# A fourth routing group, two reorderings and unread matrix products in TensorE's waits, in a graph attention plus mixture-of-experts kernel

## The chip, the cores and the metric

One core of one Trainium2 chip. The metric is the device time of the kernel in microseconds (us); where a median is given it is over several executions.

## The reference, cut to what matters

A graph attention layer over 2048 tokens of width 512 (16 heads), then eight experts with a capacity of 256 tokens each. The change lies between the two: the end of the attention layer, the router, and the seats that tokens get.

```python
x = x + _L0_gnn_ref(_layernorm(x), adj, W_seq, a1, a2, W_out, b_out)   # ends in hidden @ W_out + b_out, then elu
x = x + _L0_ffn_ref(_layernorm(x)[None], router_w, w1, w2)[0]
...
logits = x_flat @ router_w
probs = jax.nn.softmax(logits, axis=-1)
expert_idx = jnp.argmax(probs, axis=-1)
gate = jnp.take_along_axis(probs, expert_idx[:, None], axis=1)[:, 0]
onehot = jax.nn.one_hot(expert_idx, E, dtype=jnp.float32)
pos_all = jnp.cumsum(onehot, axis=0) - 1.0
pos = jnp.take_along_axis(pos_all, expert_idx[:, None], axis=1)[:, 0]
keep = (pos < C)
expert_in = expert_in.at[expert_idx, pos_c].add(x_flat * keep[:, None])
hidden = jax.nn.gelu(jnp.einsum('ecd,edf->ecf', expert_in, w1))
expert_out = jnp.einsum('ecf,efd->ecd', hidden, w2)
y = expert_out[expert_idx, pos_c] * (gate * keep)[:, None]
```

A token's seat in its expert depends on all earlier tokens that chose the same expert, and a token past the capacity is dropped.

## The kernel before, in words

The 2048 tokens are 16 tiles of 128 (T = 16). Five engines each run an instruction list of their own in program order, and semaphores order them among each other. There is no planner: the order on each engine is written out by hand.

The stage before the experts is a loop over the tiles, on all engines at once, software-pipelined. For tile t:

- VectorE forms the normalised heads (heads_of, L837) and TensorE transposes them (turn_heads); ScalarE and VectorE evacuate them as a high and a low part (headT_hi, headT_lo).
- TensorE multiplies by W_out in three products per block (project, L1102).
- VectorE adds the bias (biased), takes the positive part onto x (rectified), and after ScalarE's exp adds the rest (residual).
- ScalarE writes the row and its sum (row, L559), VectorE the negative mean (mean_of), ScalarE the centred row (centre) and its sum of squares (square).
- TensorE transposes the centred row (turn_rows, into bank 4 + t % 2), ScalarE evacuates it (rowT, L573), TensorE multiplies by the router (route, L1111, fp32), VectorE reads the logits (logit, one iteration or two later).

Routing is done in groups of tiles, GROUPS (L121), before the change 0 to 7, 8 to 12 and 13 to 15. For each group g:

- VectorE: variances(g), choose(g) (the one-hot of the best expert), scale_gaps(g), seat(g) and gate(g). In the loop the calls stand behind a fixed iteration t.
- GpSimd: the power -0.5 of the variances (L466). scale_gaps(g) waits for it: `dve.wait_ge(dev_ready, g + 2)`.
- TensorE: count(g) (L1128), small bf16 products that count the tokens of each expert ahead of each token; seat(g) waits for it.
- ScalarE: gap_exps(g); gate(g) waits for it.
- GpSimd, when both seat(g) and gate(g) are done: one indirect DMA per tile (L470) which scatters the tile's rows to the slots in DRAM.

GpSimd's list is one loop over t: at the first tile of a group the powers named in a tuple, then the wait for the group's seats, then the scatters one by one:

```python
for later in ((0,), (1, 2), ())[g]:
    pool.wait_ge(var_ready, later + 2)
    pool.tensor_tensor(newton[1][:, GROUPS[later]], ..., ALU.pow).then_inc(dev_ready, 1)
pool.wait_ge(slots_ready, 2 * (g + 1))
```

When all 16 scatters have landed, SP loads the slots of the experts (load_slots), VectorE scales them (norm_slots), TensorE transposes them (turn_slots), ScalarE and VectorE make high and low parts, and TensorE runs the experts one after the other: w1 product, gelu, w2 product, each in three fp32r products. SP's queue holds, in this order, the stores of the token rows (each waits for its row), three loads of w2 of expert 0, and the slot loads.

Of the kernel before, what the change touches and what calls it, by code (L numbers as in the profile page):

```python
# [46 lines left out]
P = 128  # L47
# [55 lines left out]
def gnn_moe(nc, x, adj, W_seq, a1, a2, W_out, b_out, router_w, w1, w2, out):  # L103
# [5 lines left out]
    T = N // P  # L109
# [8 lines left out]
    ROW = D + 4  # L118
    ACT_TILES = [j for j in range(T) if j not in DVE_TILES]
    ROW_LOADS = 4  # L120
    GROUPS = (slice(0, 8), slice(8, 13), slice(13, T))  # L121
    XB = 4
    NT, NM = 11, 8
    assert len(ACT_TILES) % NT == 0 and T % NM == 0
# [4 lines left out]
    with ExitStack() as ctx:  # L129
# [26 lines left out]
        ident = at(0, "ident", [P, P], F32)  # L156
# [276 lines left out]
        @block.gpsimd  # L433
        def _(pool):
            pool.memset(ident[:], 0.0).then_inc(pool_step, 1)
            pool.memset(ones_b[:], 1.0).then_inc(consts, 1)
            pool.memset(ones[:], 1.0).then_inc(consts, 1)
            pool.memset(slot_init[:], 0.0).then_inc(pool_step, 1)
            pool.wait_ge(pool_step, 2)
            pool.affine_select(out=ident[:], in_=ident[:], compare_op=ALU.not_equal, fill=1.0, base=0,  # L440
                               pattern=[[-1, P]], channel_multiplier=1).then_inc(consts, 1)
            pool.memset(slot_init[:].bitcast(I32)[:, D + 1:D + 2], OFF).then_inc(consts, 1)
            pool.wait_ge(consts, 3)
            pool.tensor_copy(ident_b[:], ident[:]).then_inc(consts, 1)

            pool.affine_select(out=earlier_b[:], in_=ones_b[:], compare_op=ALU.is_gt, fill=0.0, base=0,
                               pattern=[[1, P]], channel_multiplier=-1).then_inc(consts, 1)
            pool.iota(first8_i[:], pattern=[[-C, E]], base=E * C, channel_multiplier=0).then_inc(consts, 1)
            pool.memset(minus_one[:], -1.0).then_inc(consts, 1)
            pool.memset(half_power[:], -0.5).then_inc(powers, 1)  # L450

            pool.wait_ge(wseq_in, 16)
            pool.wait_ge(a_in, 48)
            for i in range(2, 4):
                times_a(pool, i).then_inc(wa_products, 1)

            pool.wait_ge(rows_in[0], 16)
            pool.iota(rows[:].bitcast(I32)[:, :, D + 1], pattern=[[P, T]], base=0, channel_multiplier=1).then_inc(token_number, 1)
            pool.wait_ge(token_number, 1)
            pool.wait_ge(powers, 1)  # L460
            for t in range(T):
                for g, s in enumerate(GROUPS):
                    if t == s.start:
                        for later in ((0,), (1, 2), ())[g]:
                            pool.wait_ge(var_ready, later + 2)
                            pool.tensor_tensor(newton[1][:, GROUPS[later]], newton[0][:, GROUPS[later]], half_power[:, GROUPS[later]],  # L466
                                               ALU.pow).then_inc(dev_ready, 1)
                        pool.wait_ge(slots_ready, 2 * (g + 1))
                        pool.wait_ge(row_ready, s.stop)
                pool.indirect_dma_start(slots_dram, bass.IndirectOffsetOnAxis(slot_i[:, t:t + 1], 0), rows[:, t, :], None,  # L470
                                        bounds_check=E * C - 1, oob_is_err=False).then_inc(scattered, 16)

            pool.wait_ge(x1_out, 16 * T)
            for e in range(E):
                for c in range(CT):
                    n = e * CT + c
                    pool.wait_ge(y_ready, n + 1)
                    pool.indirect_dma_start(out, bass.IndirectOffsetOnAxis(slot_rows[n % (2 * CT)][:].bitcast(U32)[:, D + 1:D + 2], 0),
                                            y[c][:], None, bounds_check=N - 1, oob_is_err=False).then_inc(y_out[c], 16)
            for c in range(CT):  # L480
                pool.wait_ge(y_out[c], 16 * E)
# [3 lines left out]
        def _(act):  # L485
# [63 lines left out]
            def headT_hi(t):  # L549
                act.wait_ge(heads_turned, t + 1)  # L550
                wait(act, proj_product, t - 1)
                act.activation(headsT_hi[t % 2][:].rearrange("p a b -> p (a b)"), ps[:, t % 2, :], ACT.Copy).then_inc(headsT_hi_ready, 1)
# [6 lines left out]
            def row(t):  # L559
                act.wait_ge(x1_ready, t + 1)  # L560
                act.activation(rows[:, t, 0:D], x1[t % 2][:], ACT.Identity, bias=minus_one[:, 0:1],
                               accum_out=row_sum[:, t:t + 1]).then_inc(row_ready, 1)
# [15 lines left out]
            def gap_exps(g):  # L578
                act.wait_ge(top_gap, g + 1)
                act.activation(gap_exp[:, GROUPS[g], :], gap[:, GROUPS[g], :], ACT.Exp).then_inc(top_exp, 1)  # L580

# [6 lines left out]
            for t in range(T):  # L588
                exp(t)
                if t + 2 < T:  # L590
                    headT_hi(t + 2)
                row(t)
                if t > 0:
                    rowT(t - 1)
                centre(t)
                square(t)
                if t == 10:
                    gap_exps(0)
            gap_exps(1)
            rowT(T - 1)  # L600
            gap_exps(2)

            def turn_slots(e, k):
                for c in range(CT):
# [32 lines left out]
        def _(dve):  # L637
# [227 lines left out]
            def residual(t):  # L865
                dve.wait_ge(ez_ready, t + 1)
                dve.wait_ge(rectified_ready, t + 1)
                dve.scalar_tensor_tensor(out=x1[t % 2][:], in0=ez[t % 2][:], scalar=1.0, in1=x1[t % 2][:],  # L868
                                         op0=ALU.min, op1=ALU.add).then_inc(x1_ready, 1)
# [28 lines left out]
            def scale_gaps(g):  # L898
                s = GROUPS[g]
                a, r, b = newton[0][:, s], newton[1][:, s], rstd[:, s]  # L900
                dve.wait_ge(dev_ready, g + 2)
                steps.done(dve.tensor_tensor(b, r, r, ALU.mult))
                steps.done(dve.scalar_tensor_tensor(out=b, in0=b, scalar=-0.5, in1=a, op0=ALU.mult, op1=ALU.mult))
                steps.done(dve.scalar_tensor_tensor(out=rows[:, s, D + 3], in0=b, scalar=1.5, in1=r, op0=ALU.add, op1=ALU.mult))
                dve.tensor_tensor(gap[:, s, :], gap[:, s, :], each(rows[:, :, D + 3], s), ALU.mult).then_inc(top_gap, 1)
# [29 lines left out]
            for t in range(T + 2):  # L935
                if t < T:
                    biased(t)
                    rectified(t)
                if t >= 2:
                    logit(t - 2)  # L940
                if t < T:
                    residual(t)
                if t + 2 < T:
                    headT_lo(t + 2)
                if t < T:
                    mean_of(t)
                if t + 3 < T:
                    heads_of(t + 3)
                if t == 9:
                    variances(0)  # L950
                    choose(0)
                if t == 10:
                    scale_gaps(0)
                if t == 11:
                    seat(0)
                    gate(0)
                if t == 14:
                    variances(1)
                    choose(1)
                if t == 15:  # L960
                    scale_gaps(1)
                if t == 16:
                    seat(1)
                    gate(1)
                    variances(2)
            choose(2)
            scale_gaps(2)
            seat(2)
            gate(2)

            def norm_slots(e, k):
                dve.wait_ge(slot_in[k], (e // 2 + 1) * 16 * CT if isinstance(e, int) else (e - k) * 8 * CT + 16 * CT)
# [51 lines left out]
        def _(pe):  # L1024
            pe.wait_ge(consts, 8)

            def turn(dst_bank, src, ready):
                for d in range(DK):
                    ins = pe.transpose(ps[:, dst_bank, d * P:(d + 1) * P], src[:, d * P:(d + 1) * P], ident[:])  # L1029
                ins.then_inc(ready, 1)  # L1030

            def product(dst, a_hi, a_lo, b_hi, b_lo, first, last):
                for n, (a, b) in enumerate(((a_hi, b_hi), (a_hi, b_lo), (a_lo, b_hi))):
# [111 lines left out]
            for t in range(T + 2):  # L1145
                if t < T:
                    project(t)
                if t >= 2:
                    route(t - 2)
                if t + 2 < T:  # L1150
                    turn_heads(t + 2)
                if 1 <= t <= T:
                    turn_rows(t - 1)
                if t == 10:
                    count(0)
                if t == 15:
                    count(1)
            count(2)

            def turn_slots(e):  # L1160
                for c in range(CT):
# [34 lines left out]
                        ins.then_inc(w2_used, 1)  # L1196
            pe.wait_ge(slots_ready, 2 * len(GROUPS))
            turn_slots(0)
            expert(0, 0, True)
            expert(1, 1, True)  # L1200
            with pe.Fori(1, E // 2 - 1) as i:
# [26 lines left out]
```

## Time and profile before

| | |
|---|---|
| median of 3 runs | 984.54 us (983.82 to 986.72) |
| profiled execution, its time | 985.49 us |
| profiled execution, its span | 983.8 us |
| mean granted TensorE clock | 0.967 of full |
| TensorE busy | 909.3 us, 92% of the span |
| VectorE, ScalarE busy | 723.0 and 683.0 us |
| GpSimd busy | 44.9 us |

The span is what the trace covers; the profiled execution's own time is 1.7 us more. The attention heads fill the span to 500 us, the token loop runs from there to about 590 us, the experts from about 602 us to the end. Rows of the timeline give start, duration, engine, line and operation; in square brackets stands the idle time before it and what ended it. A granted clock of 1.00 is 2.4 GHz, 0.50 is 1.2 GHz.

### The profile page before, as it was taken

To read this page: it belongs to the slowest core of one execution; us is meant where nothing else is said; L and a number is where in the kernel's file an instruction comes from. 1 tells how busy PE (TensorE), PEld (TensorE's weight loads), DVE (VectorE), ACT (ScalarE), POOL (GpSimd) and SP (SyncE) were. 2 spreads that over 40 slices of the span, in tenths; PEclk is the share of its full clock that TensorE was granted. 3 is DMA by queue.
4 is the path that set the end of the run, shared out by engine and by line. 5 is a ranking of instruction groups with operands and counts; after the bars stand their busy time and mean duration, and the time that the engine had idled before them with its cause. 6 is when DMAs were issued, how large, how long until landed. Compare 5 with 4: busy or idle time off the path is not lost.

```text
span 983.8 us, 27661 instructions
## 1 busy us (share of the span) xinstructions
PE 909.3 (92%) x11768; PEld 858.3 (87%) x11768; DVE 723.0 (73%) x1032; ACT 683.0 (69%) x657; POOL 44.9 (5%) x59
## 2 busy tenths in 40 slices
PE   1899389999999999999989974999999999999996
PEld 1899389999999999999978864989989898989895
DVE  6996698999999999999858865738374655555450
ACT  4796598999999999999928765827364544536360
POOL 3000000000000000000000051000000000000000
PEclk9999699999999999999989986999999999999999
DMA  7687211111111111112056164566656465656510
GB/s 269 233 301 268 91 45 45 46 45 46 45 45 45 45 46 45 45 45 99 3 220 236 60 224 152 183 209 206 212 189 237 175 217 191 229 171 222 189 38 13
DMA packets 54195, 133.50 MB, mean 136 GB/s; under 512 B 3890, under 2 KB 3890, under 8 KB 49984
## 3 DMA queue, kind: packets, MB, share of 16 engines
q1 hardware_dynamic: 51536, 124.25, 36.9%
q0 software_dynamic: 2560, 7.75, 2.0%
q8 instruction: 84, 1.38, 0.6%
q14 instruction: 15, 0.12, 0.0%
HBM read 115.69 MB, written 16.97 MB: 135 GB/s over the span
## 4 chain that ended last, share of the span: by engine, by line
PE 87%; DVE 5%; DMA 2%; issue 2%; ACT 1%; POOL 1%; SPq 0%; DVEq 0%; POOLq 0%; ACTq 0%
PE ps L1034 45%; PE ps L1092 24%; PE ps L1096 14%; PE ps L1029 2%; PE ps L1049 1%; DMA a_row<-s1T_dram 1%; PE ps L1115 1%; DVE w_times_a L334 1%; DVE w_score L671 1%; DMA router_sb<-in_L_ffn_router_w_dram 1%; POOL slots_dram L470 0%; DVE x L868 0%; DVE z L855 0%; DVE x L862 0%; PE ps L1072 0%
## 5 line engine op out<-in xcount | busy, mean ns | idle before, releaser
L1092 PE MATMUL ps<-tables,mask 128*128 128x132 f16 x4096 | 377.6, 222 | 15.9 <-DVE mask L810 10.8
L1092 PEld LDWEIGHTS ps<-tables,mask 128*128 128x128 fp8e4 x4096 | 374.6, 99 | 18.5 <-issue 18.1
L1096 PE MATMUL ps<-tables,adjT 128*128 128x66 f16 x4096 | 377.1, 197 | 0.0
L1096 PEld LDWEIGHTS ps<-tables,adjT 128*128 128x128 fp8e4 x4096 | 373.7, 98 | 0.0
L535 ACT ACTIVATE relu<-a_row,steep_now 128x2048 fp8e4<-128x2048 f32 x176 | 334.8, 1989 | 4.7 <-DMA a_row<-s1T_dram 4.7
L980 DVE TENSOR_TENSOR w_lo<-w_raw,w_hi 128x2048 fp32r<-128x2048 f32 x64 | 144.6, 2288 | 42.6 <-ACT w_hi L584 34.7
L614 ACT ACTIVATE h_raw<-ps 128x512 f32<-128x512 f32 x64 | 38.3, 598 | 164.5 <-PE ps L1034 164.5
L1034 PE MATMUL ps<-xT_hi,w_hi 128*128 128x256 f32 x512 | 145.5, 284 | 1.4 <-DVE xT_lo L986 1.4
L1034 PE MATMUL ps<-xT_hi,w_lo 128*128 128x256 f32 x512 | 146.1, 285 | 0.0
L1034 PE MATMUL ps<-xT_lo,w_hi 128*128 128x256 f32 x512 | 145.4, 284 | 0.0
L810 DVE TENSOR_TENSOR mask<-relu,adjT 128x512 int32<-128x512 int32 x176 | 119.1, 684 | 5.6 <-ACT relu L535 3.9
L584 ACT ACTIVATE w_hi<-w_raw 128x2048 fp32r<-128x2048 f32 x64 | 120.1, 1925 | 0.0
L794 DVE TENSOR_SCALAR above<-a_row,neg_b 128x2048 uint8<-128x2048 f32 x80 | 102.4, 1280 | 0.0
L1034 PE MATMUL ps<-w_hi,h_hi 128*128 128x512 f32 x256 | 101.6, 397 | 0.0
L1034 PE MATMUL ps<-w_hi,h_lo 128*128 128x512 f32 x256 | 101.1, 395 | 0.0
L1034 PE MATMUL ps<-w_lo,h_hi 128*128 128x512 f32 x256 | 101.0, 395 | 0.0
L1034 PEld LDWEIGHTS ps<-xT_hi,w_hi 128*128 128x128 f32 x512 | 97.7, 191 | 2.1 <-DVE xT_lo L986 1.8
L1034 PEld LDWEIGHTS ps<-xT_lo,w_hi 128*128 128x128 f32 x512 | 97.4, 190 | 0.3
L1034 PEld LDWEIGHTS ps<-xT_hi,w_lo 128*128 128x128 f32 x512 | 97.3, 190 | 0.0
L1006 DVE SCALAR_TENSOR_TENSOR y<-ps,slot_rows 128x512 f32<-128x512 f32 x16 | 11.4, 748 | 86.0 <-PE ps L1034 86.0
L993 DVE TENSOR_TENSOR h_lo<-h_raw,h_hi 128x512 fp32r<-128x512 f32 x64 | 44.1, 689 | 41.5 <-ACT h_hi L614 40.8
L1034 PEld LDWEIGHTS ps<-w_hi,h_lo 128*128 128x128 f32 x256 | 48.2, 188 | 11.3
(159 smaller groups left out, 1172.0 us busy)
## 6 DMA issues: line engine op xcount, KB each, us to landing
w_raw<-in_L_ffn_w_dram SPq DMA_DIRECT2D x64, 1024.0 KB, 5.2
adj_in<-in_adj_dram SPq DMA_DIRECT2D x16, 1024.0 KB, 4.9
a_row<-s1T_dram SPq DMA_DIRECT2D x16, 1024.0 KB, 4.6
slots_dram<-slot_init SPq DMA_DIRECT2D x1, 4128.0 KB, 17.1
slot_rows<-slots_dram SPq DMA_DIRECT2D x16, 258.0 KB, 2.9
x_in<-in_x_dram SPq DMA_DIRECT2D x16, 256.0 KB, 4.9
rows<-in_x_dram SPq DMA_DIRECT2D x4, 1024.0 KB, 8.7
out_dram<-rows SPq DMA_DIRECT2D x16, 256.0 KB
```

The lines of the kernel that those rows point to most:

```text
L535: act.activation(relus[n % NT][:], a_row[k][:], ACT.Relu, scale=STEEP, bias=steep_now[:, k, j:j + 1], saturate=False).then_inc(relu_ready, 1)
L584: act.activation(hi[:], raw[:], ACT.Copy).then_inc(w_hi_ready, 1)
L614: ins = act.activation(dst[:, 2 * g:2 * g + 2, :].rearrange("p a b -> p (a b)"), ps[:, g % 4, :], ACT.Gelu_apprx_tanh)
L794: dve.tensor_scalar(above[d][:], a_row[k][:], neg_b[:, bass.ds(h, 1), j:j + 1].rearrange("p o q -> p (o q)"), EDGE, ALU.is_gt, ALU.mult).t ...
L810: dve.tensor_tensor(masks[j % NM][:].bitcast(I32), source[:].bitcast(I32), adjT[:, j, :].bitcast(I32), ALU.bitwise_and).then_inc(mask_read ...
L980: dve.tensor_tensor(lo[:], raw[:], hi[:].bitcast(F32), ALU.subtract).then_inc(w_ready, 1)
L993: dve.tensor_tensor(h_lo[:, pair, :], h_raw[:, pair, :], h_hi[:, pair, :].bitcast(F32), ALU.subtract).then_inc(h_ready, 1)
L1006: dve.scalar_tensor_tensor(out=y[c][:], in0=ps[:, 4 + c, :], scalar=r[:, D:D + 1], in1=r[:, 0:D], op0=ALU.mult, op1=ALU.add).then_inc(y_re ...
L1029: ins = pe.transpose(ps[:, dst_bank, d * P:(d + 1) * P], src[:, d * P:(d + 1) * P], ident[:])
L1034: ins = pe.matmul(dst, a, b, start=first and n == 0, stop=last and n == 2, skip_group_check=True)
L1092: ins = pe.matmul(node_ps[:, n, 0:2 * VC], masks[j % NM][:, cols].bitcast(F8), tb[:, j, 0:2 * VC], start=(j == 0 and n % 2 == 0), stop=Fal ...
L1096: ins = pe.matmul(node_ps[:, n, 0:2 * VC].rearrange("p (b c) -> p b c", b=2)[:, :, DC:VC], adjT[:, j, cols].bitcast(F8), tb[:, j, 2 * VC:3 ...
```

## The change

Routing goes in four groups in place of three; GpSimd's powers, VectorE's group calls, ScalarE's gap_exps and TensorE's counts are placed anew; rowT(14) goes ahead of row(15) on ScalarE. A new function keep_awake issues fp32 products of the identity with itself into PSUM bank 0, which nobody reads; it is called at six places of TensorE's list: (5) behind turn_rows(14), (5) behind route(14), (3) behind count(2), (6) behind route(15), (40) behind count(3) and (4) behind the first expert's turn_slots.

```diff
-    GROUPS = (slice(0, 8), slice(8, 13), slice(13, T))
+    GROUPS = (slice(0, 8), slice(8, 11), slice(11, 14), slice(14, T))
...
-                        for later in ((0,), (1, 2), ())[g]:
+                        for later in ((0,), (1,), (2, 3), ())[g]:
...
+                if t == T - 1:
+                    rowT(t - 1)
                 row(t)
-                if t > 0:
+                if 0 < t < T - 1:
                     rowT(t - 1)
                 centre(t)
                 square(t)
                 if t == 10:
                     gap_exps(0)
-            gap_exps(1)
+                if t == 13:
+                    gap_exps(1)
             rowT(T - 1)
             gap_exps(2)
+            gap_exps(3)
...
+                if t == 14:
+                    gate(1)
                 if t + 2 < T:
                     headT_lo(t + 2)
...
-                if t == 14:
+                if t == 12:
                     variances(1)
                     choose(1)
+                if t == 13:
+                    scale_gaps(1)
+                    seat(1)
                 if t == 15:
-                    scale_gaps(1)
+                    variances(2)
+                    choose(2)
                 if t == 16:
-                    seat(1)
-                    gate(1)
-                    variances(2)
-            choose(2)
-            scale_gaps(2)
-            seat(2)
-            gate(2)
+                    variances(3)
+                    scale_gaps(2)
+                    seat(2)
+                    gate(2)
+            choose(3)
+            scale_gaps(3)
+            seat(3)
+            gate(3)
...
+            def keep_awake(times):
+                for n in range(times):
+                    pe.matmul(ps[:, 0, 0:P], ident[:], ident[:], start=True, stop=True)
+
...
                     turn_heads(t + 2)
+                if t == T:
+                    keep_awake(5)
                 if 1 <= t <= T:
                     turn_rows(t - 1)
+                if t == T - 1:
+                    keep_awake(5)
                 if t == 10:
                     count(0)
-                if t == 15:
+                if t == 13:
                     count(1)
-            count(2)
+                if t == T:
+                    count(2)
+                    keep_awake(3)
+            keep_awake(6)
+            count(3)
+            keep_awake(40)
...
             turn_slots(0)
+            keep_awake(4)
             expert(0, 0, True)
```

The added lines of gate(1) stand in VectorE's loop between residual(t) and headT_lo.

## Rows read from the trace of the kernel before

**Rows 1.** The page: chain that ended last, shares of the span by engine.
```profile
PE 87%; DVE 5%; DMA 2%; issue 2%; ACT 1%; POOL 1%; SPq 0%; DVEq 0%; POOLq 0%; ACTq 0%
```

**Rows 2.** The same chain in order of time: start us, us, what.
```profile
570.97 2.76 PE ps L1034 x12
...
595.13 3.03 DMA slots_dram<-rows,slot_i
...
602.35 1.96 PE ps L1029 x8
...
605.70 24.50 PE ps L1034 x192
```

**Rows 3.** Timeline of GpSimd, 545 to 612 us.
```profile
566.45 1.43 POOL L470 DMA_INDIRECT slots_dram<-rows,slot_i  x1 [10.38 <-DVE rows L923]
...
576.32 0.97 POOL L470 DMA_INDIRECT slots_dram<-rows,slot_i  x1 [0.30 <-issue]
577.38 1.25 POOL L466 TENSOR_TENSOR newton<-newton,half_power 128x5 f32<-128x5 f32 x1
585.10 0.85 POOL L466 TENSOR_TENSOR newton<-newton,half_power 128x3 f32<-128x3 f32 x1 [6.48 <-DVE newton L896]
586.13 1.04 POOL L470 DMA_INDIRECT slots_dram<-rows,slot_i  x1 [0.17 <-issue]
...
595.13 0.97 POOL L470 DMA_INDIRECT slots_dram<-rows,slot_i  x1 [0.30 <-issue]
```

**Rows 4.** Timeline of VectorE, 545 to 612 us.
```profile
565.27 0.21 DVE L923 RECIPROCAL rows<-rt 128x8 f32<-128x8 f32 x1
...
568.83 0.69 DVE L842 TENSOR_TENSOR heads<-hid,rden 128x512 f32<-128x512 f32 x1
...
573.75 0.69 DVE L855 TENSOR_TENSOR z<-ps,bout_bc 128x512 f32<-128x512 f32 x1 [1.07 <-PE ps L1034]
...
575.27 0.69 DVE L868 SCALAR_TENSOR_TENSOR x<-ez,x 128x512 f32<-128x512 f32 x1
...
584.89 0.13 DVE L896 TENSOR_SCALAR newton<-row_sq 128x3 f32<-128x3 f32 x1
...
587.37 0.18 DVE L885 TENSOR_REDUCE rt<-logits 128x3 f32<-128x24 f32 x1
...
588.33 0.15 DVE L902 TENSOR_TENSOR rstd<-newton 128x3 f32<-128x3 f32 x1
...
589.10 0.18 DVE L911 TENSOR_TENSOR rt<-ps,oh_b 128x24 f32<-128x24 f32 x1
...
589.88 0.17 DVE L922 TENSOR_REDUCE rt<-rt 128x3 f32<-128x24 f32 x1
```

**Rows 5.** Timeline of TensorE's products, 560 to 612 us.
```profile
577.59 0.95 PE L1115 MATMUL ps<-router_sb,xn2T 128*128 128x8 f32 x8
...
578.90 0.44 PE L1136 MATMUL ps<-oh_b,ones_b 128*128 128x40 bf16 x12
581.75 1.88 PE L1115 MATMUL ps<-router_sb,xn2T 128*128 128x8 f32 x8 [2.41 <-ACT xn2T L576]
583.48 1.09 PE L1029 MATMUL ps<-ident,xn 128*128 128x128 f32 x4
...
588.52 0.54 PE L1136 MATMUL ps<-oh_b,ones_b 128*128 128x24 bf16 x15
```

**Rows 6.** Timeline of ScalarE, 560 to 612 us.
```profile
576.72 0.58 ACT L576 ACTIVATE xn2T<-ps 128x512 f32<-128x512 f32 x1
577.20 0.71 ACT L567 ACTIVATE xn<-rows 128x512 f32<-128x512 f32 x1
```

**Rows 7.** Slices of 1 us: slice, its length, TensorE busy (records), granted clock, DMA share, GB/s.
```profile
509.00:510.00 1.00, 1.00 (x4) 0.51 1.04 399
...
581.00:582.00 1.00, 0.25 (x2) 0.83 0.00 0
...
608.00:609.00 1.00, 1.00 (x6) 0.52 0.00 0
```

## Prediction

> **What bounds the kernel now.** I read three views in this order. First the chain of work by engine [rows 1]: 87% of the span is TensorE, so only its time, or a wait of TensorE, is worth anything. Then the chain in order of time [rows 2]: from 605.70 to 976 us it is expert products back to back with slot transposes between, which this change does not touch. Ahead of it lies the one long hole that the change can reach: TensorE's count of the last routing group ends at 589.06 [rows 5] and its next work, the transposes of the first expert's slots, starts at 602.35. What is to be seen in rows 2 is that the hole is one serial tail behind the last scatter: 3.03 us landing, then the slot load, VectorE's scaling of the slots, transposes. So the first question is when the last scatter is issued. The third view, the timelines, answers it. On GpSimd [rows 3] eight scatters (tiles 8 to 15) run without a pause from 586.13 to 595.13, 9.00/7 = 1.286 us apart; they start right behind the power of group 2, which waited for the variances of tile 15. The second question is the clock: TensorE is idle from 579.34 and the granted clock falls two thirds into the slice 581 to 582, and is back at full only at 608.96, 3.3 us after the expert began [rows 7].
>
> **Part 1, the groups and GpSimd's queue.** Groups become tiles 0-7, 8-10, 11-13, 14-15. VectorE's work is moved, not saved: a three-tile group costs 0.96 us of choosing, 0.77 of scaling, 0.78 of seating and 0.39 of gate [rows 4], with 0.07 for the variances. A fourth group adds about 2.9 us of VectorE work and one more power (0.85), most of it in waits.
>
> Iteration 12 of the token loop ends its heads at 569.44 [rows 4] and now also runs variances(1) and choose(1): 1.03, so iteration 13 starts at 570.5. TensorE's count(1) (11 small products, after 578.90's twelve in 0.44 [rows 5]) delays project(14) by 0.4, which VectorE does not wait for. Iteration 13's bias to residual takes 2.1 (573.75 to the end of 575.27's row [rows 4]), row sum and mean_of 1.0 more (ScalarE's row starts as the residual ends and takes 0.72, the accumulator read comes behind): 573.65. Now comes scale_gaps(1), which needs the power of group 1. That power stands in GpSimd's queue behind the eight scatters of group 0. These start only after gate(0) at iteration 11, which nothing moves: 566.45, the eighth ends at 577.29, and a power follows at 577.38 [rows 3]. With three columns it takes 0.85, ready at 578.3. In the kernel before this was harmless, because scale_gaps(1) came at 581.32. Now **VectorE stands still from 573.65 to 578.3, 4.65 us**, and all of tiles 14 and 15 is queued behind it.
>
> From there: scaling and seat(1) to 579.8. Iteration 14: bias to residual ends 2.1 later, 581.95; gate(1) ends 582.35. GpSimd goes on about 0.17 after what releases it: the power at 585.10 came 0.08 after the variances of 584.89 ended, the scatter at 586.13 came 0.18 after that power. The very first scatter came 0.97 after its gate (565.27 + 0.21 to 566.45); I take that for a cost of the first one and keep it as upper bound, +0.8 once [rows 3, 4]. Scatters of tiles 8, 9, 10 run 582.5 to 586.4, during time in which GpSimd idled before. If row(14) starts 582.08, rowT(13) starts 582.80 and reaches TensorE at 583.43.
>
> TensorE in this schedule: rowT(12) comes behind row(13), at 573.5, route(12) at 574.1, turn_rows(13) to 575.4, project(15) 2.76 more [rows 2], 578.2. Then it has nothing until 583.43: 5.2 us idle, and no unread product stands in that wait. An idle stretch of 2.3 us took the clock away before [rows 7], so route(13) runs at 1.2 GHz: 1.73 us from start to the next operation, against 0.81 [rows 5]. Then turn_rows(14), 0.9: 586.1.
>
> **Part 2, the unread products.** Each is a full fp32 product of 128x128 by 128 columns, which this trace does not have. Nearest rows: the router's fp32 products, two records each with 8 columns, take 0.81/4 = 0.20 us at full clock and 1.73/4 = 0.43 at half [rows 5]; two fp32 transposes, the same columns, take 0.45 at half [rows 5] and so 0.23 at full. I take 0.23 and 0.45, as the column count is that of the transposes; the bounds are 0.20 and, if weights and columns do not overlap, 0.43 at full clock. The Trainium skill, "FP8 and Floating Point Precision", section TensorE Precision Notes, says that true FP32 takes four passes through the array; 4 x 128 columns at 2.4 GHz would be 0.21 us, and the forty at the end 8.5 us in place of 9.2.
>
> keep_awake(5) after turn_rows(14) ends at 586.1 + 5 x 0.45 = 588.3. It stands ahead of route(14), whose input is there by 586.9: a wait of 1.4 us put on the path. TensorE is now busy from 583.43 on; the clock has come back 3.3 us after the start (608.96) and as late as 7 us after it (509.98, busy from 502.95) [rows 7]. I take 588, in between and nearer the unbroken case. route(14) ends 589.1; second keep_awake(5), 1.15, to 590.25; turn_rows(15) to 590.7; count(2), 14 small products, to 591.2.
>
> The Trainium skill, "TensorE: Matmul & The Clock Gate", section Step-by-step, says that matrix products stay in program order and only weight loads are pulled ahead. That speaks against these products: none can be skipped when real work becomes ready. By it the two fives cost their 3.4 us in full, as the sum above has them; could they be passed over, the last scatter would come about 2 us sooner.
>
> **Part 3, rowT(14) ahead of row(15).** On ScalarE rowT holds the engine 0.48, centre 0.71 [rows 6]. rowT(14) now waits for turn_rows(14) on the slow TensorE and starts at 586.3, so row(15) starts at 586.8 though its residual is there at 586.2: 0.55 late, mean_of(15) at 587.65. That delays variances(2) and choose(2) to 588.7, still hidden behind route(14). If route were not held, the swap would gain about the same 0.5. At nothing, then; its cover is keep_awake(5).
>
> **End of routing.** VectorE: logit(14) 589.25, variances(3), scale_gaps(2) to 590.2 (its power, 587.9 to 588.75, is ready). seat(2) needs count(2): 591.4 to 592.2, gate(2) 592.55. Scatter 11 is issued at 592.7. Tiles 14 and 15: logit(15) at 592.9, then 0.9 + 0.77, count(3) by 594.7, seat and gate by 596.1, ahead of GpSimd's turn for tile 14 (592.7 + 3 x 1.286 = 596.6). So five scatters in a row, the last at 592.7 + 4 x 1.286 = 597.85, against 595.13: **+2.7 us**. The stores of rows 14 and 15 and, behind them in SP's queue, the three w2 loads go later with row(15), by some 6 us; ScalarE's w1 copies, behind its last gap_exps, go later too. I put both at nothing: the tail of landing, slot load and transposes covers the copies, and w2 is wanted only behind the first half of the first expert. Without that cover they would cost up to those 6 us.
>
> **What the clock gives back.** keep_awake(40) runs 594.7 to about 603.9; the slots' transposes would start at 602.35 + 2.7 = 605.05, 1.15 us later, less than the 2.3 after which the clock fell. So eight transposes take 0.95 instead of 1.96 [rows 2], a gain of 1.0, and the first expert products, 3.3 us of them at half clock (605.70 to 608.96) [rows 2, 7], need half of that; I take 1.4 and not 1.6, because the first product's start-up does not shrink. keep_awake(4), 0.92, fits in the 1.4 us in which TensorE waits for the low parts. **-2.4 us.**
>
> Sum: +2.7 - 2.4 = +0.3. The profiled execution took 985.49 (span 983.8); that makes 985.8. The median of the three runs is 0.95 lower, 984.54 plus 0.3 is 984.8. I name 985.3, between the two.
>
> **Rivals.**
> A, slower: the clock gain is lost. If the forty products end early (602.7 at 0.20 each) or the tail is longer (0.8 if the first-use cost returns), TensorE idles 2.3 us or more before 605.05 and drops back. Price 2.4, so +2.7: 988.2; with the late clock (TensorE at full only at 590.4, +1.0) 989.2. For it: 1.15 of idle is only half of what sufficed before. Against: 40 products at 0.23.
> B, slower: forty products overrun. It decides from (605.05 - 594.7)/40 = 0.26 us per product. At 0.43 they end at 611.9: 6.9 more, 992.7. Against it: the transposes' 0.23 already contains a weight load for each.
> C, a little faster: the clock never falls in the 5.2 us. route(13) then ends at 584.2, the fives cost 1.15 each, gate(2) is at 590.5, last scatter 595.8: +0.7 - 2.4 = -1.7, 983.8.
> D, clearly faster: VectorE does not stand still, because the eight scatters are out by 573.7. Then tile 14 is routed near 583.7, gate(2) near 585, gate(3) near 590.5, last scatter 591.8: -3.3 - 2.4 = -5.7, 979.8. Against it: 1.286 us per scatter in all sixteen rows and a fixed start. A milder form covers what I have priced too high.
>
> **Chances.** Forecast (between -0.8 and +1.5) 0.47; A 0.24; B 0.07; C 0.12; D 0.10. The range 982.3 to 989.2 leaves out B and most of D; the likeliest case alone spans 984 to 987. What a measurement of this kernel can tell from no change is 0.3%, 3.0 us. Faster than that: D, 0.10. Slower: most of A with its late clock, and B, with a little of the forecast's tail: 0.28. Within: 0.62.
>
> **What the profile after would show.** VectorE idle before the scaling of group 1, released by GpSimd's power at about 578.3, 4 to 5 us long. TensorE idle about 578.2 to 583.4, its granted clock 0.5 somewhere from 580 to 588. Scatters in runs of 8, 3 and 5 on GpSimd, the last issued near 597.8. Unread products about 0.23 us each, ending near 604, and the first expert's products 0.118 apart from the start. Wrong would make me: a power that overtakes scatters, a product dearer than 0.26, or a clock that falls between the forty and the transposes.

## The result, and the profile after

The change makes the kernel slower by a quarter of a per cent: 988.56 us (median of 20 runs, 986.56 to 989.91) against 986.24 (20 runs, 983.82 to 988.07), ratio 1.0024 with a 95% interval of 1.0017 to 1.0031. That is +2.3 us. The likeliest case of the prediction was +0.3, at 985.3; the measured time lies near the upper end of its range, 982.3 to 989.2, and the change inside "within 0.3%", on the slow side.

The profiled execution of the changed kernel took 988.06, its span is 986.3, 2.5 more than before. 0.5 of that was there before the routing began (ScalarE's last evacuation of the heads starts at 500.01 against 499.50), ahead of anything that the change touches. The rest is in the stretch that the change touches. First the chain in order of time, to be held against [rows 2] (start us, us, what):

```profile
583.35 1.88 PE ps L1130 x8
585.22 0.95 PE ps L1040 x4
586.17 2.13 PE ps L1045 x10
588.30 1.51 PE ps L1130 x8
589.81 2.33 PE ps L1045 x10
592.14 0.75 PE ps L1040 x4
...
600.43 2.51 DMA slots_dram<-rows,slot_i
603.34 3.00 DMA slot_rows<-slots_dram
606.37 0.56 DVE slot_xn L987
607.06 0.64 PE ps L1040 x4
...
609.70 23.05 PE ps L1049 x192
632.75 0.87 PE ps L1040 x8
```

L1045 is keep_awake: the two fives stand in the chain, 2.13 and 2.33 us, between the last routes and the count that seat(2) waits for. The last scatter is issued at 600.43 and not 595.13; the expert's first product comes at 609.70 and not 605.70; the first expert's w1 half takes 23.05 and not 24.50. The four steps are:

| step | before | after | difference |
|---|---|---|---|
| heads' end to last scatter | 499.50 to 595.13 | 500.01 to 600.43 | +4.8 |
| last scatter to first slot transposes | 7.22 | 6.63 | -0.6 |
| transposes to first expert product | 3.35 | 2.64 | -0.7 |
| w1 half of the first expert | 24.50 | 23.05 | -1.45 |
| sum | | | +2.05 |

GpSimd after, for [rows 3], and VectorE's two waits, for [rows 4]:

```profile
576.32 0.97 POOL L470 DMA_INDIRECT slots_dram<-rows,slot_i  x1 [0.30 <-issue]
577.31 0.91 POOL L466 TENSOR_TENSOR newton<-newton,half_power 128x3 f32<-128x3 f32 x1
583.10 1.04 POOL L470 DMA_INDIRECT slots_dram<-rows,slot_i  x1 [4.88 <-DVE rows L927]
...
590.17 0.70 POOL L466 TENSOR_TENSOR newton<-newton,half_power 128x2 f32<-128x2 f32 x1 [1.43 <-DVE newton L900]
595.27 1.04 POOL L470 DMA_INDIRECT slots_dram<-rows,slot_i  x1 [4.41 <-DVE rows L927]
```

```profile
578.25 0.16 DVE L906 TENSOR_TENSOR rstd<-newton 128x3 f32<-128x3 f32 x1 [4.00 <-POOL newton L466]
...
582.09 0.18 DVE L927 RECIPROCAL rows<-rt 128x3 f32<-128x3 f32 x1
...
593.26 0.18 DVE L915 TENSOR_TENSOR rt<-ps,oh_b 128x24 f32<-128x24 f32 x1 [2.47 <-PE ps L1151]
...
594.26 0.18 DVE L927 RECIPROCAL rows<-rt 128x3 f32<-128x3 f32 x1
```

The seventh scatter takes 0.97 us in the changed kernel (575.05) and took 1.44 before:

```profile
574.58 1.44 POOL L470 DMA_INDIRECT slots_dram<-rows,slot_i  x1 [0.30 <-issue]
```

So the eighth starts at 576.32 in both kernels, though the first one started 0.5 later in the changed one.

The square brackets are what is to be read: 4.00 us of VectorE, ended by GpSimd's power (L466) that stood behind the eighth scatter, and 2.47 us ended by TensorE's count (L1151). TensorE itself, and its granted clock in slices of 1 us, for [rows 5, 7]:

```profile
583.35 1.88 PE L1130 MATMUL ps<-router_sb,xn2T 128*128 128x8 f32 x8 [4.44 <-ACT xn2T L576]
...
596.57 9.18 PE L1045 MATMUL ps<-ident 128*128 128x128 f32 x80
607.06 1.06 PE L1040 MATMUL ps<-ident,slot_xn 128*128 128x128 f32 x8 [1.31 <-DVE slot_xn L987]
```

```profile
582.00:583.00 1.00, 0.00 (x0) 0.71 0.06 16
...
591.00:592.00 1.00, 1.00 (x7) 0.50 1.06 414
592.00:593.00 1.00, 1.00 (x16) 0.67 1.05 403
```

TensorE waits 4.44 us for route(13), the clock falls at 582.4 and comes back only at 592.7. The forty products are 80 records in 9.18 us, 0.23 each.

SP's queue issues the three loads of w2, 1 MB each. First before, then after:

```profile
581.97 1.58 SPq L389 DMA_DIRECT2D w_raw<-in_L_ffn_w_dram  x3
```

```profile
588.26 1.56 SPq L389 DMA_DIRECT2D w_raw<-in_L_ffn_w_dram  x3
```

### The profile page after: what moved, and what is told of

Its sections match the earlier page's. It is cut to its first block, busy times and chain, and to the rows that moved or that the text cites. A ratio compares the mean times of both kernels' runs of the same rounds, so it can differ in the third digit from the quotient of the medians.

```text
span 986.3 us, 27958 instructions
## 1 busy us (share of the span) xinstructions
PE 924.6 (94%) x11906; PEld 873.3 (89%) x11906; DVE 725.3 (74%) x1049; ACT 683.2 (69%) x658; POOL 45.1 (5%) x60
## 4 chain that ended last, share of the span: by engine, by line
PE 86%; DVE 6%; DMA 2%; issue 2%; ACT 2%; POOL 1%; SPq 0%; DVEq 0%; POOLq 0%; ACTq 0%
PE ps L1049 45%; PE ps L1107 23%; PE ps L1111 13%; PE ps L1040 2%; PE ps L1064 1%; ACT relu L535 1%; DMA a_row<-s1T_dram 1%; PE ps L1130 1%; POOL slots_dram L470 1%; DVE w_times_a L334 1%; DMA router_sb<-in_L_ffn_router_w_dram 1%; DVE w_score L675 1%; PE ps L1045 0%; DVE heads L846 0%; PE ps L1087 0%
```

## The experiments

Each experiment has two readings. One is the median against the kernel before, with its interval. The other comes from its profile and leaves out chance earlier in the kernel: the time from the first scatter of all (tile 0) to the last scatter's issue, to its landing (SP's slot load or the DMA row), and to the first transposes of expert 1, behind which all kernels are alike (353.3 to 353.6 us from there to the end in every profile). The second reading is one execution each, and the two readings of a change differ by up to 1.6 us.

| kernel | median | ratio (95%) | to last issue | landing of the last | to expert 1's transposes |
|---|---|---|---|---|---|
| before | 986.24 | 1 | 28.7 | 3.0 | 63.75 |
| changed | 988.56 | 1.0024 (1.0017, 1.0031) | 33.5 | 2.5 | 65.8 |
| groups_alone | 990.14 | 1.0039 (1.0025, 1.0052) | 29.8 | 5.3 | 68.0 |
| products_alone | 985.37 | 0.9990 (0.9981, 0.9999) | 28.7 | 4.3 | 64.5 |
| products_alone_56 | 983.69 | 0.9978 (0.9969, 0.9988) | 28.7 | 4.1 | 62.6 |
| old_row_order | 988.11 | 1.0022 (1.0014, 1.0031) | 31.5 | 4.85 | 66.1 |
| products_in_gap | 987.88 | 1.0016 (1.0007, 1.0025) | 29.5 | 5.4 | 65.5 |
| early_power | 983.43 | 0.9971 (0.9962, 0.9980) | 25.5 | 6.1 | 62.5 |
| early_power_62 | 983.09 | 0.9974 (0.9964, 0.9984) | 25.5 | 5.6 | 61.0 |
| w2_behind_slots | 978.54 | 0.9927 (0.9913, 0.9941) | 25.5 | 2.5 | 57.95 |
| changed_w2_behind_slots | 986.53 | 1.0008 (0.9997, 1.0020) | 31.8 | 2.5 | 64.0 |
| three_groups_w2_behind_slots | 984.28 | 0.9978 (0.9966, 0.9989) | 28.5 | 2.55 | 61.7 |
| no_small_products | 981.85 | 0.9959 (0.9945, 0.9973) | 25.5 | 2.8 | 60.3 |
| no_small_products_36 | 979.71 | 0.9940 (0.9927, 0.9954) | 25.5 | 2.75 | 58.2 |

The kernel before ran again beside each set (medians 985.65 to 986.27), and each ratio is against those runs. The unread products change nothing that is computed, in any of these.

**Groups without products.** All six keep_awake calls are taken out of the changed kernel.

```diff
-                if t == T:
-                    keep_awake(5)
...
-            keep_awake(40)
...
-            keep_awake(4)
```

> The changed kernel without any unread product. Theory (VectorE's 4.0 us wait for the power of group 1 makes the loss, the products in route's way add to it, the warm clock gives 2.2 back): the two fives gone take 3.0 us off the seat of group 2 (590.2 for 593.26), the last scatter is issued at 597.4 instead of 600.43, the clock's 2.2 us are lost, so 0.8 us below the changed kernel: 987.7, +1.5 over the kernel before; VectorE's wait of 4.0 us stays. Rival (the groups cost nothing, the products are the whole loss): within 0.5 us of the kernel before, last scatter near 595.6.

VectorE's wait was there (4.01 us) and the last issue came 3.75 us sooner than in the changed kernel, where 3.0 was expected. Yet the time rose, to 990.14, 2.4 above the theory's 987.7. The chain says why:

```profile
596.31 5.28 DMA slots_dram<-rows,slot_i
601.99 2.99 DMA slot_rows<-slots_dram
605.00 0.56 DVE slot_xn L987
605.69 1.96 PE ps L1040 x8
...
609.05 25.47 PE ps L1049 x192
```

The last scatter took 5.28 us to land, not 2.51. What the sooner issue gained was lost in the DMA queues, and the warm clock (0.7 + 2.4 us here) came on top. The rival is wrong too. So the four groups as placed, with the moves of calls and of rowT(14) that belong to them, cost 3.9 us, and neither theory had the landing in it.

**Products without the groups.** The kernel before, with forty and later 56 products behind count(2) and four behind the slot transposes.

```diff
             count(2)
+            keep_awake(40)
...
             turn_slots(0)
+            keep_awake(4)
```

> The kernel before with forty unread products behind the last count and four behind the first expert's slot transposes, nothing else. Theory: routing is as before (last scatter 595.1), the forty start at 589.1 at half clock and end between 599.9 (clock back after 3.3 us) and 602.7 (after 9.3 us), the transposes start at 602.4 to 602.8 at full clock, and the first expert is warm from its first product: -2.1 us, 984.1. Rival (a clock kept up by unread products gives nothing, the first expert waits for its operands anyway): no difference, 986.2.

> The kernel before with 56 unread products behind the last count (40 ended 4.3 us before the transposes and the clock fell), and four behind the first expert's slot transposes. Theory: they end 0.6 to 0.8 us before the transposes, the clock stays at 1.00 through transposes and first expert: -2.1 us against the kernel before, 984.1 (40 gave -0.9). Rival (holding the clock is worth nothing in the end): -0.9 or less.

Forty ended at 596.1, 4.3 us before the transposes at 600.45, and the granted clock had fallen at 598.5. The four products behind the transposes then ran at half clock and held the first expert product by 0.3 us. So forty were too few, and that was no test of the clock: -0.9 by the medians, and +0.7 by the stretch in the profile. With 56 the wait is 0.38 us, the clock stays, transposes to first product take 2.64 and the w1 half 23.05, just as in the changed kernel. The two together are 2.2 us less than before [rows 2]; measured are -2.0 against the runs beside it. In the profile the stretch is only 1.2 shorter, as the last scatter landed in 4.06 us and not 3.03; why it landed later, with the same lists ahead of it, stays open. The gain of the products is real: they hold the clock through the last wait.

**The old order of row(15) and rowT(14).**

```diff
-                if t == T - 1:
-                    rowT(t - 1)
                 row(t)
-                if 0 < t < T - 1:
+                if t > 0:
                     rowT(t - 1)
```

> The changed kernel with row(15) ahead of rowT(14) again on ScalarE. Theory: row(15) starts 0.5 to 0.65 us earlier, w2 loads and choose(2) with it, but route(14) stands behind five unread products, so count(2) and the last scatter stay: 988.5, within 0.5 us of the changed kernel; the granted clock comes back as late as there (near 592.7). Rival (the swap gives something or costs something by itself): more than 1 us either way.

No difference that can be told: 988.11 against 988.56, in sets of runs a time apart. The profile is worth more than the median here. The clock came back at 587.6, 5.1 us after TensorE went busy at 582.47, and not after 9.3 us as in the profile of the changed kernel and as the theory had it. The last issue was 2.0 us sooner, and the landing ate it:

```profile
597.57 4.85 DMA slots_dram<-rows,slot_i
```

Whether the swap or chance brought the clock back sooner, one profile does not say.

**Eighteen more products where TensorE idled, ahead of route(13).**

```diff
+                if t == T - 1:
+                    keep_awake(18)
                 if t >= 2:
                     route(t - 2)
```

> The changed kernel with 18 more unread products between project(15) and route(13), where TensorE idled from 578.9 to 583.35; VectorE's wait stays. Theory: 18 x 0.23 = 4.2 us fill the idle stretch, the granted clock stays 1.00 from 570 to the end; route, transposes and the two fives run at full clock, count(2) ends near 589.5 instead of 593.1, last scatter about 3.4 us earlier (597.0): 985.1, -1.1 against the kernel before. Rival (the clock does not matter there, the chain is VectorE's and ScalarE's): under 0.5 us. Rival (unread products do not hold the clock): it falls near 582 all the same and the time is that of the changed kernel, 988.5.

The clock stayed at 1.00 throughout the routing, and the last issue came 4.0 us sooner than in the changed kernel. The result is 987.88, only 0.7 less. Again the landing (5.36 us) took it, and the forty products now ended 4.8 us before the transposes, so that the clock fell there and the first product came 3.6 us after the transposes' start, not 2.64. The theory (985.1) had neither.

**The power of group 1 ahead of tile 3's scatter.**

```diff
             for t in range(T):
+                if t == 3:
+                    pool.wait_ge(var_ready, 3)
+                    pool.tensor_tensor(newton[1][:, GROUPS[1]], ..., ALU.pow).then_inc(dev_ready, 1)
...
-                        for later in ((0,), (1,), (2, 3), ())[g]:
+                        for later in ((0,), (), (2, 3), ())[g]:
```

> The changed kernel with the power of group 1 placed ahead of the scatter of tile 3 in GpSimd's list instead of behind that of tile 7; the products stay. Theory: the power is done near 572.2, VectorE no longer waits (0 instead of 4.0 us), project(15) is followed by route(13) with under 1 us of idle so the clock stays at full, seat and gate of group 2 end near 586.6 instead of 594.5, the last scatter is issued near 592.5 instead of 600.4: -7.9 us against the changed kernel, 980.6, that is -5.6 against the kernel before. Rival (tiles 14 and 15 are bound by their own chain and by the products, the wait was slack): the last scatter moves by less than 2 us, 986.5 to 988.5.

> The kernel early_power with 62 unread products at the end in place of 40. Theory: they end at 586.9 + 62 x 0.23 = 601.1, 0.5 us before the transposes at 601.6; the clock stays at 1.00, transposes 1.0 us and first products 1.4 us shorter, the four products behind the transposes no longer at half clock: -2.2 us, 981.2. Rival (the clock's price at the start of an expert is made up for later, as TensorE then waits for the w1 parts): 983.4.

VectorE's wait is gone; mean_of(13) at 573.03 and the scaling at 573.10 stand back to back:

```profile
573.03 0.15 DVE L881 TENSOR_SCALAR rows<-row_sum 128x1 f32<-128x1 f32 x1 [0.28 <-ACT rows L565]
573.10 0.15 DVE L910 TENSOR_TENSOR rstd<-newton 128x3 f32<-128x3 f32 x1
```

The last issue is 8.0 us sooner than in the changed kernel, as worked out (7.9). About half of that is the wait of 4.0; the granted clock also stays at 1.00 through the routing, which in products_in_gap was worth 4.0 by itself. The time is 5.1 us less and not 7.9 (983.43, where 980.6 was expected), because the landing takes 6.1 us and because the forty end 5.5 us before the transposes. With 62 the clock is held. That profile shows 1.5 us less, the median 0.3: not to be told apart in the medians, and short of the 2.2 expected.

**The w2 loads behind the slot loads.** Applied to early_power (there with 44 products at the end), to the changed kernel, and to the kernel before with 54 products at the end and four behind the slot transposes. In SP's list, before the move, the three w2 loads of expert 0 stood ahead of the wait for the scatters.

```diff
-            sp.wait_ge(heads_ready, T)
-            for c in range(WC - 1):
-                load_w2(0, c)
...
             sp.wait_ge(scattered, 16 * T)
             load_slots(0, 0)
             load_slots(1, 1)
+            sp.wait_ge(heads_ready, T)
+            for c in range(WC - 1):
+                load_w2(0, c)
```

> The kernel early_power with the three w2 loads of expert 0 moved in SP's queue behind the slot loads, and 44 unread products in place of 40 at the end. Theory (in early_power the scatters' landing, 6.1 us for the last against 2.5 in the changed kernel, is the DMA engines' time for the 3 MB of w2 in front of it, and the clock is lost in 5.5 us of idle): last scatter issued at 591.3 as there but landed by 594, slot transposes at 598.2 instead of 601.6, products end at 597.1, so the clock stays: -3.4 - 2.2 = -5.6 against early_power's 983.4, 977.8. Rival (the landing is slow because five scatters queue behind each other, w2 or not): transposes at 601 or later, products idle, 983. Rival (w2 then comes too late for the first expert): ScalarE waits for w2 and TensorE for its low part in expert 0, time 981 or more with the first transposes nevertheless near 598.

> The changed kernel with only the three w2 loads moved behind the slot loads in SP's queue; the power of group 1 stays behind the scatter of tile 7. Theory (the changed kernel has two bounds that lie close together, the last scatter's issue at 597.6 to 600.4, by how soon the clock comes back, and the DMA engines, which are free of w2 only 14 to 15 us after its issue at 587 to 588): with w2 out of the way the landing takes 2.5 us, VectorE's wait of 4 us stays, so the time is 985.5 to 988, some 1 to 2 us under the changed kernel's 988.5. Rival (w2's place is all that was wrong, the power's does not matter): 978.5, as w2_behind_slots with the early power.

> The kernel before with 54 unread products at the end, four behind the first slot transposes, and w2 behind the slot loads; three groups, nothing else. Theory (in the kernel before the scatters' issue bounds the landing, w2 costs it only 3.03 - 2.5 = 0.5 us): 0.5 us under products_alone_56, 983.2; so the four groups with the early power are worth 983.2 - 978.5 = 4.7 us beside the other two edits. Rival (w2's place alone made the gain of w2_behind_slots, the groups give nothing): 979.

This settles the landing. First early_power, then w2_behind_slots, in stretches: us, TensorE, weight loads, VectorE, ScalarE, GpSimd busy, granted clock, DMA share, GB/s:

```profile
590.00:594.00 4.00, 4.00 (x38) 4.00 (x37) 0.00 (x0) 4.00 (x3) 1.95 (x2) 1.00 1.03 388
```

```profile
590.00:594.00 4.00, 4.00 (x38) 4.00 (x37) 0.75 (x1) 3.99 (x3) 1.40 (x2) 1.00 0.24 88
```

```profile
590.72 2.51 DMA slots_dram<-rows,slot_i
593.64 3.08 DMA slot_rows<-slots_dram
596.75 0.56 DVE slot_xn L990
597.44 0.64 PE ps L1043 x4
...
600.08 23.06 PE ps L1052 x192
```

With w2 out of the way the DMA engines are a quarter busy and the last scatter lands in 2.51 us, though it is issued as long after the first one, 25.5 us. The clean comparison is with early_power_62, which keeps the clock too: there the landing is 5.6 us, and the stretch 3.05 us longer. The time is 978.54, 0.7% below the kernel before, the best of the study and below both kernels. ScalarE's first copy of w2 starts at 604.21 without having waited, so w2 comes in time.

The move alone, in the changed kernel with its late power, gives 986.53: no difference from before that can be told, 2.0 us below the changed kernel and 8.0 above w2_behind_slots. In its profile the landing is 2.5 us, as in the changed kernel's; what is gained there is an issue 1.7 us sooner, since the clock was back at 588.1, 5.6 us after TensorE became busy, and this time no landing ate it. So the power's place counts for far more than w2's, but only together do they give what either promises. With three groups the same move gives 984.28, not less than products_alone_56; there the transposes started as the 54 products ended, at 602.2, while SP's slot load at 597.11 would have allowed them 4.05 us later (as 600.34 to 604.39 in changed_w2_behind_slots), at 601.2. So 1 us of this is my count of products. By the medians the four groups with the early power are then worth 984.28 - 978.54 = 5.7 us beside the other two edits, 4.7 without that overrun, as expected; the rival, that w2's place made the gain, is wrong.

**Without the small products.** w2_behind_slots without the two fives, the three and the six, and with 48 products at the end (36 in no_small_products_36) in place of 44.

```diff
-                    keep_awake(5)
...
-            keep_awake(44)
+            keep_awake(48)
```

> The kernel w2_behind_slots without the unread products in 5, 5, 3 and 6, and with 48 in place of 44 at the end. Theory (without VectorE's wait TensorE's idle stretches in iterations 14 to 17 are under 1.5 us each, route waits for ScalarE's row and not for the products): the clock stays at 1.00 or falls late, last scatter issued within 0.5 us of there: 978.0 to 979.5. Rival (the small products hold the clock in the routing stage): it falls near 580 to 586, route, count and the first of the 48 run at half clock, the products overrun or the scatter is 1 to 2 us later: 980 to 981.

> The kernel w2_behind_slots without the unread products in 5, 5, 3 and 6 and with 36 in place of 44 at the end (48 ended at 602.6, some 2.5 us after the slots were ready). Theory (the 3.3 us that the run with 48 lost were mostly the overrun): the 36 end 2.8 us earlier, about when the slots are ready, so 979.3, within 1 us of w2_behind_slots' 978.5; what is left is the half clock of route and transposes behind 583.7. Rival (the small products' hold on the clock in the routing stage is worth 2 us or more by itself): 981 or more.

The clock fell at 583.4, and the 48 started at half clock and overran: 3.3 us above w2_behind_slots. With 36, 1.2 above by the medians and 0.3 by the stretch in the profile. From the first scatter to the last issue all three take 25.5 us, so the small products did nothing for the routing once VectorE no longer waited; what they spare is the half clock at the head of the long run. In the first of these two expectations the theory was 2.3 us too low, since it had not seen the fall of the clock; the second held.

## Why the prediction came out as it did

The time lies in the range, and that is in part luck. The forecast's own band, -0.8 to +1.5, was missed by a change of +2.3. The measured 988.56 is the price of rival A (988.2), and A's mechanism, a clock lost ahead of the slot transposes, did not happen. About 1.2 us of the distance to 985.3 is the base: 985.0 was taken from three runs and one profile, and twenty runs give 986.24. The rest are two sizes on the path, the clock's return and GpSimd's lag. A third step, w2 at nothing, was wrong in its mechanism.

**GpSimd's queue: right.** The power of group 1 was ready at 578.2 (578.3 predicted), VectorE waited 4.00 us (4.65), tiles 14 and 15 went late with it, and early_power showed that the loss hangs on this wait: taking it away, and the fall of the clock with it, moves the last issue by 8.0 us. One reading of the rows was wrong, "1.286 us per scatter in all sixteen rows": two of the steps before are 1.73 and 1.74 (566.45 to 568.18, 574.58 to 576.32), and the second of them is 1.28 in the changed kernel.

**TensorE's idle stretch and the fall of the clock: right.** 4.44 us idle (5.2 predicted), clock at half from 582.4.

**The return of the clock: wrong.** The step took 588. In the profile of the changed kernel it was 592.7, 9.3 us after TensorE became busy at 583.35, in old_row_order 5.1 us after. The two fives cost 4.5 us and not 3.4, route(14) 1.5 and not 0.8. Gate(2) ended at 594.44 and not 592.55, 1.9 us late. That products keep their order held: route(14)'s input was there at 586.81, and it began at 588.10, behind the five.

**GpSimd's 0.17 after a release: wrong.** The 0.97 of [rows 3, 4] was no cost of the first scatter. From the gate's end to the scatter it was 0.83 both times (582.27 to 583.10, 594.44 to 595.27); the short lag belongs to a scatter that follows other GpSimd work. That is 0.66 more on the path. With the 1.9 it makes the 2.6 by which the last issue, at 600.43, missed 597.85; the 0.5 ahead of the routing and the 0.6 by which VectorE waited less cancel, as it came to the power 0.6 later and left it when forecast (578.25).

**The late w2 loads at nothing: wrong.** The prediction named w2's use and not what w2 does to the scatters. SP issued the loads at 588.26 for 581.97. The 3 MB then keep the DMA engines at a share near 1.0 for eight to twelve us. Where the four-group kernels issued the last scatter 9 to 11 us behind w2, it landed 14.3 to 15.7 us after w2's issue (587.18 to 601.6 in groups_alone, 587.49 to 601.8 in products_in_gap, 586.76 to 602.4 in old_row_order, 582.34 to 597.4 in early_power). In the three-group kernels, where it was issued 13.2 us behind w2, it landed 16.2 to 17.5 us after w2 (before, products_alone_56, products_alone); why later stays open. So this is a bound with some spread, not a fixed delay. In the changed kernel's profile it did not show: the issue was so late, 12.2 us behind w2, that the landing took 2.51. But with both sizes right it would have stood in the way. Old_row_order is that case: issued at 597.57, where the forecast has 597.85, the scatter landed at 602.42 and not at 600.9, and the median was 988.11. So the changed kernel has two bounds within about a microsecond, and taking the late clock away leaves the other. Products_in_gap shows the same: issued 4.0 us sooner, done 0.7 sooner. How soon the clock came back in the other nineteen runs of the changed kernel no trace shows; the profiled one has one of the two lowest mean granted clocks of the twenty (0.973, the others up to 0.977), so its late return may not be typical.

**The unread products' price and what the warm clock gives: right.** 0.23 us each (80 records in 9.18), the wait behind them 1.31 (1.15 predicted), clock kept. Transposes to first product -0.7 (-1.0 predicted; the evacuations that TensorE waits for did not shrink), w1 half -1.45 (-1.4). By the Trainium skill, "FP8 and Floating Point Precision", section TensorE Precision Notes, four passes would be 0.21, an estimate; the row says 0.23.

**The row order at nothing: not contradicted.** 988.11 against 988.56; but the two profiles differ in the clock's return, so that the swap's own worth stays open.

**The rivals.** A's price of 2.4 us for a lost clock came out near: products_alone_56 gained 2.0 by keeping it, 2.2 in the two steps. It did not happen in the changed kernel, but did in three of the variants, each time with the products ending 4.3 to 5.5 us early. B did not come: a product costs 0.23. C's assumption was built in products_in_gap, which lost the clock ahead of the experts, and gives 0.7 us against the changed kernel, not the 2.0 between its case and the forecast's. D's assumption, no wait of VectorE, was built in early_power: 5.1 us less than the changed kernel, w2's bound included, where D had 6.0 less than the forecast.

## What to carry to other kernels

Before an operation is placed earlier on one engine, look at where its producer stands in another engine's queue: here a power of 0.9 us behind eight scatters of 1.28 cost 4 us, and moving it five scatters forward was worth 5. When a wait disappears, ask what ran under it; the 3 MB of weights that hid behind the routing became the next bound and had to be moved behind the slot loads. Unread products paid about 2 us in the last long wait, where they ended 0.4 to 1.3 us ahead of the real work; 4.3 to 5.5 us ahead they lost the clock, and as an overrun they held the work up. The short ones in the routing were worth 0.3 to 1.2 us once VectorE's wait was gone, and lay in the way while the clock was low. Count them anew after each change to what they wait beside.

## What the runs showed of the hardware that was not expected

- The same TensorE list brings the clock back at very different times: TensorE busy from 583.35 at half clock until 592.7 in the changed kernel, from 582.47 to 587.6 in old_row_order, from 582.49 to 588.1 in changed_w2_behind_slots. With the other list of products_alone it took from 585.30 to 588.3. It fell 2.4 us after the last product in products_alone (596.12, 598.5) and 5.3 us after it in early_power (596.08, 601.4); in old_row_order 3.6 us of idle behind the forty did not lose it. A plan that needs it to the microsecond will miss.
- The last indirect scatter of 128 rows lands in 2.5 to 2.8 us where SP's 3 MB of loads come after it, and in 4.1 to 6.1 us while they are under way (2.51 and 3.03 where they were nearly through), although the two are issued on different queues.
- GpSimd's scatters take 0.97 us and stand 1.28 apart; the seventh took 1.44 in the three-group kernels and 0.97 in the changed one, and no run says why. The first scatter behind a wait for a gate starts 0.83 to 0.97 us after the gate, one that follows a power 0.17 to 0.19 us after it.
